# Soft mixture of experts on one core: other PSUM bank pairs for the second-slot units, and the first sequence's mask and weights placed between the last three units

**Profile.** How to read it: one execution, slowest core, us unless ns; L and a number is a source line. 1 busy time by engine, 2 the same in 40 slices (tenths; PEclk the granted TensorE clock), 3 DMA queues, 4 the chain that set the end, 5 groups by cost and what they waited for, 6 DMA issues and landing times. The chain is left out here.

```text
span 542.5 us, 13583 instructions
## 1 busy us (share of the span) xinstructions
PE 514.5 (95%) x5421; PEld 422.2 (78%) x5421; DVE 315.8 (58%) x743; ACT 252.8 (47%) x823; POOL 103.1 (19%) x189
## 2 busy tenths in 40 slices
PE   6999999999999999999978899899989999999996
PEld 5888888965565566666867664588889999999985
DVE  3348679677767767755227866577723444434443
ACT  1244343456566567644347658757732322323220
POOL 6380000021042144041223760000100000000000
PEclk9999999999999999999989999899999999999999
DMA  6190000000000000000074000600059999899733
GB/s 246 29 316 3 2 0 1 2 1 1 1 1 2 1 1 1 2 2 1 1 306 160 2 2 2 234 1 2 1 221 408 314 359 383 319 325 310 196 53 123
DMA packets 20722, 58.80 MB, mean 108 GB/s; under 512 B 3042, under 2 KB 9796, under 8 KB 20548
## 3 DMA queue, kind: packets, MB, share of 16 engines
q1 hardware_dynamic: 14756, 49.47, 24.7%
q0 software_dynamic: 1056, 4.33, 4.2%
q10 hardware_dynamic: 4848, 4.13, 2.6%
HBM read 53.21 MB, written 4.33 MB: 106 GB/s over the span
## 5 line engine op out<-in xcount | busy, mean ns | idle before, releaser
L1152 DVE TENSOR_REDUCE qk<-banks 128x4 f32<-128x1024 f32 x48 | 58.8, 1225 | 39.5 <-PE banks L615 39.5
L2092 PE MATMUL banks<-slots_t,w 64*128 64x128 f32 x1344 | 80.7, 272 | 1.1 <-PEq L1323 1.1
L2092 PEld LDWEIGHTS banks<-slots_t,w 64*128 64x128 f32 x1344 | 79.1, 188 | 1.5 <-issue 1.3
L615 PE MATMUL banks<-qk_t 16*128 16x256 f32 x384 | 54.4, 400 | 2.6 <-DVE qk L1152 2.4
L622 PE MATMUL banks<-qk_t 17*128 17x256 f32 x384 | 54.4, 400 | 0.0
L615 PEld LDWEIGHTS banks<-qk_t 16*128 16x128 f32 x384 | 33.2, 184 | 20.3 <-issue 13.7
L2195 DVE TENSOR_REDUCE tokens<-banks 128x192 f32<-128x384 f32 x32 | 17.8, 557 | 47.2 <-PE banks L2123 47.2
L931 ACT ACTIVATE wk_t<-banks 128x512 f32<-128x512 f32 x48 | 26.1, 595 | 32.8 <-PE banks L622 32.8
L355 POOL TENSOR_TENSOR qk<-qk,att_rms 128x384 f32<-128x384 f32 x14 | 11.4, 837 | 150.6 <-ACT att_rms L903 150.6
L2165 ACT ACTIVATE yn_t<-banks,b_sb 128x128 f32<-128x128 f32 x64 | 18.3, 368 | 45.3 <-PE banks L2092 45.3
L2165 ACT ACTIVATE tokens<-banks,b_sb 128x128 f32<-128x128 f32 x64 | 18.3, 369 | 44.7 <-PE banks L2092 44.7
(11 more groups left out here) (251 smaller groups left out, 1128.6 us busy)
## 6 DMA issues: line engine op xcount, KB each, us to landing
w<-in_w SPq DMA_DIRECT2D x28, 768.0 KB, 10.6
w<-in_w2e SPq DMA_DIRECT2D x24, 384.0 KB, 11.9
yn_t<-in_w SPq DMA_DIRECT2D x4, 768.0 KB, 10.3
yn_t<-in_w2e SPq DMA_DIRECT2D x8, 384.0 KB, 12.5
rows_scratch<-tokens ACTq DMA_DIRECT2D x28, 96.0 KB, 7.5
yn_all<-rows_scratch POOLq DMA_DIRECT2D x7, 384.0 KB, 9.8
w<-in_w_slot SPq DMA_DIRECT2D x4, 576.0 KB, 8.9
w_slot<-in_w_slot SPq DMA_DIRECT2D x3, 576.0 KB, 5.7
```

The source lines that it names most:

```text
L615: last_best = nc.tensor.matmul(g.ps[MAXES[hh]][:, half * SEQ:(half + 1) * SEQ], g.qk_t[bn_ % 2][row:row + HDIM, bq, 0, half * P:(half + 1) ...
L1152: nc.vector.tensor_reduce(to, flat(MAXES[0], MAXES[1] + 1).rearrange("p (h t n) -> p h t n", h=2, n=SEQ), AX.X, ALU.max, negate=True).then ...
L2092: return nc.tensor.matmul(bank[:, j * P:(j + 1) * P], g.w1[n % BUFS][rows, first + j * P:first + (j + 1) * P], x, start=start, stop=stop, ...
```

**Timings so far.**

| quantity | before |
|---|---|
| median of three runs | 542.5 us |
| the profiled execution, its own time | 544.31 us |
| its span in the trace | 542.5 us |
| granted TensorE clock, mean | 0.994 |
| TensorE busy | 514.5 us (95%) |
| VectorE busy | 315.8 us (58%) |
| ScalarE busy | 252.8 us (47%) |
| GpSimd busy | 103.1 us (19%) |

**Reference program.**

```python
DIM, GROUP, E1, S1, E2 = 192, 64, 8, 16, 4
slots = jnp.einsum('bGgd,bGges->bGesd', xg, disp1)
yn = _l2norm(slots) * scale * gamma2[None, None, :, None, :]
means = yn.reshape(b, G, E1, m, ns, d).mean(axis=4)
se2 = jnp.einsum('bGkmd,kdf->bGkmf', means, w_slot2)
se2 = se2.reshape(b, G, E1, m, E2, d).transpose(0, 1, 2, 4, 3, 5)
se2 = _l2norm(se2) * scale
logits2 = jnp.einsum('bGksd,bGkemd->bGksem', yn, se2)
disp2 = jax.nn.softmax(logits2, axis=3)
comb2 = jax.nn.softmax(logits2.reshape(b, G, E1, S1, E2 * m), -1)
slots2 = jnp.einsum('bGksd,bGksem->bGkemd', yn, disp2)
```

**Modification.** The change is of order, banks and waits; no arithmetic is added or dropped except ten of the sixteen filler matmuls (`keep_busy`). Unit 1 now stands ahead of the last sequence's turn. The logits of sequence 0 stand behind unit 6 and ahead of unit 7, and its mask, row exponentials, column maxima, column exponentials, weights and dispatch stand between the turns and copies of units 4 to 7. The logits and mask of sequence 1 stand ahead of the copies of unit 7.

```diff
@@ -1396,8 +1396,8 @@
         COLS = 2 * DIM
         PAIRED = E1 // 2
         UNITS = 2 * PAIRED
-        MADE = (2, 4, 2, 4, 0, 2, 4, 0)
-        SE2_TURN = (6, 7)
+        MADE = (2, 6, 2, 6, 0, 2, 6, 2)
+        SE2_TURN = (4, 5)
 
         def parts(u, c):
 
@@ -1425,7 +1425,7 @@
             "row_inverted", "comb_scaled", "logits_turned", "col_maxed", "col_exped", "col_inverted",
             "dispatched", "disp_turned", "disp_kept", "weights_made", "weights_kept", "inputs_made",
             "inputs_kept_s", "inputs_kept_v")}
-        LOGITS, COLUMNS, DISP, WEIGHTS, INPUTS = (2, 3), 4, 0, 5, (6, 7)
+        LOGITS, COLUMNS, DISP, WEIGHTS, INPUTS = (0, 1), 6, 2, 7, (4, 5)
         cols4 = lambda bank: bank.rearrange("p (g n) -> p g n", g=GPS)
 
         def inputs(n, c):
@@ -1532,13 +1532,14 @@
                     pe.wait_ge(F["comb_kept"], BATCH - 1)
                     pe.wait_ge(F["disp_kept"], BATCH)
                 if u == 1:
-                    pe.wait_ge(F["slots_normed"], GPS * BATCH)
+                    pe.wait_ge(F["comb_kept"], BATCH)
+                    pe.wait_ge(F["rest_kept"], BATCH - 1)
                 if u in (2, 3):
                     pe.wait_ge(S["normed"], u - 1)
                 if u == PAIRED:
                     pe.wait_ge(F["last_kept"], 1)
                 if u > PAIRED:
-                    pe.wait_ge(S["normed"], u - 2)
+                    pe.wait_ge(S["normed"], u - 2 if u < UNITS - 1 else UNITS - 2)
 
                 def means(x, rows, chunk):
                     return g.means_t[rows, chunk, first + x, groups, :].rearrange("p g m -> p (g m)")
@@ -1561,8 +1562,7 @@
                 pe.wait_ge(S["kept_v"], 4 * k)
                 pe.wait_ge(S["kept_s"], 4 * k)
                 if k == 0:
-                    pe.wait_ge(F["rest_kept"], BATCH - 1)
-                    pe.wait_ge(F["comb_kept"], BATCH)
+                    pe.wait_ge(F["slots_normed"], GPS * BATCH)
                 for c in range(2):
                     for e in range(E2):
                         last = nc.tensor.transpose(g.ps[SE2_TURN[c]][:, e * P:(e + 1) * P],
@@ -1573,7 +1573,7 @@
                 if n == 0:
                     pe.wait_ge(S["kept_v"], 4 * PAIRED)
                     pe.wait_ge(S["kept_s"], 4 * PAIRED)
-                    pe.wait_ge(S["normed"], UNITS - 2)
+                    pe.wait_ge(S["normed"], PAIRED + 1)
                 if n == BATCH // 2:
                     pe.wait_ge(S["kept_v"], 4 * UNITS)
                     pe.wait_ge(S["kept_s"], 4 * UNITS)
@@ -1658,17 +1658,23 @@
             turn_yn(BATCH - 2)
             turn_comb(BATCH - 1)
             pe.wait_ge(F["rest_kept"], BATCH - 2)
-            keep_busy(nc, g, 1, 16)
+            keep_busy(nc, g, 1, 6)
+            make_se2(1)
             turn_last(BATCH - 1)
-            make_se2(1)
             for u in range(2, UNITS):
                 make_se2(u)
+                if u == UNITS - 2:
+                    make_logits(0)
                 turn_se2(u - 2)
-            make_logits(0)
+            turn_logits(0)
+            make_logits(1)
             turn_se2(UNITS - 2)
-            turn_logits(0)
+            make_weights(0, range(0, GPS))
+            turn_disp(0)
             turn_se2(UNITS - 1)
-            for n in range(1, BATCH):
+            turn_logits(1)
+            make_inputs(0)
+            for n in range(2, BATCH):
                 make_logits(n)
                 make_weights(n - 1, range(0, PAIRS))
                 turn_disp(n - 1)
@@ -1755,7 +1761,7 @@
                 if n >= W:
                     act.wait_ge(D["weights_made"], n - W + 1)
                 else:
-                    act.wait_ge(S["made"], UNITS)
+                    act.wait_ge(S["made"], PAIRED + 1)
                 for gr in range(GPS):
                     nc.scalar.activation(comb2[n % W][:, gr, :], masked_logits[n % W][:, gr, :], ACT.Exp,
                                          bias=neg_row[:, n, gr:gr + 1], accum_out=sum_row[:, n, gr:gr + 1]
@@ -1799,12 +1805,15 @@
                     keep_se2(u - 2)
                 if u == 2:
                     keep_last(BATCH - 1)
-            row_exp(0)
+                if u == UNITS - 2:
+                    row_exp(0)
+            col_exp(0)
             keep_se2(UNITS - 2)
-            col_exp(0)
+            keep_disp(0)
             keep_se2(UNITS - 1)
             for n in range(1, BATCH):
-                keep_disp(n - 1)
+                if n > 1:
+                    keep_disp(n - 1)
                 row_exp(n)
                 col_exp(n)
                 keep_inputs(n - 1)
@@ -1942,18 +1951,24 @@
             norm_se2(1)
             sum_last(BATCH - 1, slice(4, 7))
             keep_se2(0)
-            for u in range(2, UNITS - 1):
+            for u in range(2, UNITS - 3):
                 norm_se2(u)
                 keep_se2(u - 1)
+            norm_se2(UNITS - 3)
             mask(0)
+            norm_se2(UNITS - 2)
+            keep_se2(UNITS - 4)
+            invert_row(0)
+            keep_se2(UNITS - 3)
+            col_max(0)
             norm_se2(UNITS - 1)
             keep_se2(UNITS - 2)
-            col_max(0)
-            invert_row(0)
+            dispatch(0)
+            mask(1)
             keep_se2(UNITS - 1)
-            dispatch(0)
             for n in range(1, BATCH):
-                mask(n)
+                if n > 1:
+                    mask(n)
                 keep_weights(n - 1)
                 col_max(n)
                 invert_row(n)
```

**After the run.** New time over old: 0.9952, so close to no change.

The changed kernel takes 539.52 us (median of 7 runs, 538.79 to 539.91), beside 541.82 us for the kernel before in the same comparison (7 runs, 540.72 to 544.23). The ratio is 0.9952 with a 95% interval of 0.9937 to 0.9967: faster by 0.48%, or (1 - 0.9952) x 541.82 = 2.6 us. A second comparison gave 539.26 us (6 runs) beside 542.11 us (17 runs), ratio 0.9942 [0.9922, 0.9961].

What follows compares the result with a forecast made beforehand. The prediction took TensorE to bound the kernel where the change acts. It summed 542.5 - 2.2 - 1.8 = 538.5 us and predicted 538.6 us, with 537.0 to 541.0 holding it 8 times in 10.

Steps and rivals of the forecast that it cites:

- that step: Start of the units: six fillers instead of sixteen and unit 1 ahead of the last turn start unit 2 2.2 us earlier.
- what TensorE gains before the experts arrives at the end: Through the experts: the chain of waits is TensorE's matmuls, so time gained before them should arrive at the end.
- the later sequences keep their pace: After the third sequence's logits: later sequences run at the same pace, as their order is unchanged.
- moved the first sequence's row exponentials under unit 7: End of the units: TensorE's 2.35 us idle time during ScalarE's row exponentials, ahead of unit 6's copies, goes.
- new waiting for the first dispatch: End of the units: TensorE waits about 1.2 us because VectorE does unit 6's copies (1.00 us) first.
- 1.0 us for unit 7's copies: Before the first inputs: TensorE waits about 1.0 us, as the second sequence's logits no longer cover unit 7's copies.
- The step that failed: Directly behind the 2.35 us idle time: granted clock 0.54 for 3.5 us, costing about 1.6 us more.
- so 4.0 us go: End of the units: 2.35 us idle time and about 1.6 us of slow clock both go, before new waits.
- 1.8: End of the units, net gain in us: 4.0 less new waits of about 1.2 and 1.0, if the clock stays full.
- sign to look for: Third sequence's logits: should begin about 3.9 us before 357.87.
- The strongest way to no gain: Between the last units: new gaps drop the clock and longer ScalarE and VectorE queues delay unit 7's turn; about 543.5 us.
- The largest chance, 0.69: Whole kernel: faster by over 0.5% at 0.69, against 0.27 for within 0.5% and 0.04 for slower by over 0.5%.

Runs made afterwards that it cites:

- the first half of the change alone: Kernel before with two bank pairs trading roles, unit 1 ahead of the last turn and 6 fillers instead of 16: 541.11 us, ratio 0.9987.
- the second half alone: Changed kernel with 16 fillers and unit 1 behind the last turn, so only the first sequence's steps between the last units: 540.83 us, ratio 0.9976 to before.

**Why the prediction was right in direction and too large.**

**The main cause of the measured gain, by the traces, is the first half of the change: unit 1 stands where ten filler matmuls and a wait for VectorE's norms would stand.** From the fillers to unit 2 TensorE takes 4.48 us instead of 6.57, which is 2.09 us beside the 2.6 us measured in all. With the fillers cut from 16 to 6 and nothing moved, the interval is 5.55 us; so 1.02 us come from the fillers and 1.07 us from the move. The prediction gave 2.2 us for it, and that step held.

Whole runs bear this split out only in part. With the first half of the change alone the kernel took 541.11 us and with the second half alone 540.83, beside 541.79 for the kernel before: 0.7 and 1.0 us, and for the first half the ratio's interval (0.9969 to 1.0006) does not exclude that nothing was gained. Against this stands that in the profiled execution with the first half alone the 2.09 us were still whole at 520.57 us, and were lost behind that point in one wait and one half-clock stretch (some 3 us at a granted clock of 0.50), at a place that every one of these kernels has.

**TensorE's matmuls carry the gain through the experts.** The prediction said that what TensorE gains before the experts arrives at the end, and that the later sequences keep their pace. From the third sequence's logits to TensorE's last group of matmuls but one (L2123, in the changed kernel L2138) it is 167.73 to 167.83 us in all eight profiled executions, whatever kernel they ran. The sum of the two halves is 2.09 + 0.51 = 2.60 us by intervals in traces without a half-clock stretch there; the medians moved by 2.3 and 2.85 us in two comparisons. What follows, the wait for the last transfer, differs from execution to execution. First a second profiled execution of the kernel before, which ran at full clock, then the changed kernel:
```profile
522.87 1.57 PE L2123 MATMUL banks<-w,yn_t 64*128 64x192 f32 x16 [1.01 <-DVE yn_t L2185]
...
530.73 5.42 PE L2131 MATMUL banks<-yn_all,mix_t 128*64 128x192 f32 x64 [0.94 <-DMA yn_all<-tokens]
```
```profile
521.04 1.57 PE L2138 MATMUL banks<-w,yn_t 64*128 64x192 f32 x16 [1.01 <-DVE yn_t L2200]
...
529.77 5.42 PE L2146 MATMUL banks<-yn_all,mix_t 128*64 128x192 f32 x64 [1.81 <-DMA yn_all<-tokens]
```
The length of this wait does not belong to the change: the kernel before waited 1.68 us in one profiled execution and 0.94 in the other, the changed one 1.81 and 1.00. Together with a later start it is why the two executions shown are just 0.9 us apart in their spans (539.0 and 538.1): the fillers began 0.77 us later in the changed kernel (317.37 against 316.60), and from the third logits to the end it took 0.93 us longer (184.80 against 183.87), for the most part because the last transfer took 5.86 us instead of 4.99.

**The waits at the end of the units came out nearly as forecast.** The prediction moved the first sequence's row exponentials under unit 7, so that TensorE's wait of 2.35 us for unit 6's copies goes, and it did go. Its price was about 1.2 us of new waiting for the first dispatch, because VectorE copies unit 6 first, and 1.0 us for unit 7's copies; the trace has 1.19 us, with just this order on VectorE, and 0.81. It left out a wait of 0.35 us ahead of unit 6's turn, which went too. Together 2.70 us of waiting became 2.00, and the interval from unit 2 to the third logits fell by 0.51 us where no clock was lost.

**The step that failed is the clock.** The prediction said that directly behind the idle time the granted clock is 0.54 for 3.5 us, "which costs about 1.6 us more", "so 4.0 us go". Its size was nearly right (from unit 7's turn to the third logits 7.96 us with the stretch and 6.54 without, so 1.42 us), but it was counted as if every execution paid it. The same kernel, profiled again, waited 2.34 us at the same place and went on at a clock of 1.00. Of 64 executions of the kernel before, 45 had a mean clock of 0.999 or 1.00 and so no such stretch (these are the undisturbed ones). With that wait filled by matmuls, and nothing else changed, the time was 541.64 us beside 541.79. So the second half of the change is worth 0.51 us in an undisturbed execution and not 1.8. Without the clock the prediction's own terms are 2.2 + 2.35 - 2.2 = 2.35 us, beside the 2.60 of the intervals. The same error is in its sign to look for, the third logits 3.9 us earlier: counted from the first filler they came 4.03 us earlier than in the trace that had the stretch (35.93 us instead of 39.96), and 2.60 us earlier than in the one without it (38.53). The Trainium skill, page "TensorE: Matmul & The Clock Gate", section "What's actually happening", says that the engine's activity is watched in a rhythm that runs free of the kernel, so that the same kernel shows different numbers of slow matmuls at its start from run to run. By that rule equal waits can be followed by different clocks too; the traces agree in this (eight turns that take 1.94 us in one and 1.06 us in the other, behind waits of 2.35 and 2.34 us), but no run here shows that this rhythm is the reason.

**The strongest way to no gain did not come.** It said that the new gaps drop the clock, that longer queues of ScalarE and VectorE add a wait ahead of unit 7's turn, and that the kernel ends at 543.5 us. The 13 executions of the changed kernel are all at 0.999 or 1.00, and unit 7's turn follows the dispatch's with no idle time in front.

**The base was a little high.** The sum started from 542.5 us, the median of three runs, one of them at 544.23; the median of the 64 later executions of the kernel before is 541.99 us, and beside the changed kernel it took 541.82. That the forecast of 538.6 us came within 0.9 us of the 539.52 measured is in part luck: the gain was put 1.6 us too high (3.9 against 2.3 by the medians), and the base 0.7 us too high, which worked against it. The largest chance, 0.69, stood on a gain of over 0.5%; 0.48% and 0.58% were measured.

**What the clock still adds.** The second half of the change alone gave 540.83 us beside 541.79, more than its 0.51 us. It takes away one place where a half-clock stretch can begin: two profiled executions have one behind the 2.35 us wait, the kernel before and the same with fewer fillers. The counts point the same way: of the kernels in which that wait stands 35 of 88 executions had a stretch somewhere, and of those in which it is gone or filled 3 of 38. But a mean clock does not say where the stretch was, and in two other profiled executions, those with one half of the change alone, it lay behind the wait for the last transfer. What stays open is why stretches came more often with the first half alone (7 of 12 executions) and with fewer fillers and nothing moved (9 of 12) than in the kernel before (19 of 64), and why even the undisturbed executions with the first half alone are only 541.54 - 540.18 = 1.4 us below those of before, 0.7 us less than its interval says. The length of the wait for the last transfer, 0.94 to 2.04 us in the eight profiled executions, is larger than that difference, but it is known for these eight only.

**What to carry to other kernels.**

Measure a change in the stretch that it touches, as an interval between two rows that both traces have, and hold that against the median; a difference of two spans mixes in starts, transfers and clock stretches from elsewhere. Before a half-clock stretch is put into a sum, look at a second execution of the same kernel, or at the mean clock of every run: with 19 of 64 executions at a lower clock, a stretch of 1.42 us is worth at most 19 / 64 x 1.42 = 0.4 us in the mean of this kernel (an estimate from these two numbers), and next to nothing in its median. Where fillers bridge a wait, look for real work whose inputs are already there, and whose output can be put in a bank that is free: cutting the fillers gave half of the 2.09 us, and the moved unit the other half. In the changed kernel the last norm (L1852) ends at 318.43 + 1.39 = 319.82 us and the turn that needs it begins at 321.05, so some of the six fillers that are left may be spare too; no run tries it.

**What the runs showed of the hardware.**

TensorE's granted clock fell to 0.50 in several places, during or shortly behind idle times of about 2 us, and stayed there for some 3 us: at 2.35 us of idle time at the end of the units (0.54 over 3.5 us, in one trace of the kernel before and in the one with fewer fillers), and behind 2.04 and 1.96 us of waiting for the last transfer (0.50 from 530 to 533 us with the first half alone, and from 533 to 536 us with the second half alone). There 64 matmuls took 7.10 us instead of 5.42. The first trace of before has one more, upstream of the change and behind 1.75 us of idle time, which no other trace has. A window of it:
```profile
275.00:280.00 5.00, 3.60 (x21) 2.91 (x21) 0.76 (x2) 2.04 (x9) 1.17 (x2) 0.70 0.99 390
```
The waits of 2.35 and 1.75 us, equal to 0.01 us, were followed by a clock of 1.00 in other executions, as were waits of 1.68 to 1.81 us for the last transfer. After the 1.19 and 0.81 us of idle time in the changed kernel the clock stayed at 1.00 in both of its traces.
